# Edge scores of a graph attention layer: four partial scores per head from TensorE instead of two, without the joining step on VectorE

### What is the reference?

```
diff  = hr_dst - hr_src
score = s_src + s_dst + einsum('hed,hd->he', diff, a_dif)
      + einsum('hed,hd->he', abs(diff), a_abs)
      + einsum('hed,hd->he', hr_src * hr_dst, a_prd)
alpha = leaky_relu(score, negative_slope=0.2)
m     = segment_max(alpha, src)
ex    = exp(alpha - m[src])
att   = ex / segment_sum(ex, src)[src]
```

### Which lines change?

The joining instruction and its semaphore go. `head_weight` holds one set of columns for each of the four chunks, and TensorE multiplies each chunk into its own strip of 32 columns: four matmuls in the source where there were two. The fourth strip takes no source terms, so its matmul starts a fresh sum. Four strips are copied and stored where there were three, and the softmax loads five parts and adds four times. Its fifth part takes the buffer of the second, and its load waits for the add that used that buffer.

```diff
-                for i in range(KF // 2):
-                    ins = v.tensor_scalar(head_weight[:, i, :], head_sum[:, :], minus_prd[:, 2 * i + 1:2 * i + 2], None, ALU.mult)
+                for c in range(KF):
+                    ins = v.tensor_scalar(head_weight[:, c, :], head_sum[:, :], minus_prd[:, c:c + 1], None, ALU.mult)
...
-                for c in range(PARTS):
+                for c in range(STRIPS):
                     sp.dma_start(scores[c * HEADS:(c + 1) * HEADS, n * 2 * GE:(n + 1) * 2 * GE],
                                  score[u % BUFS][c * STRIP:c * STRIP + HEADS, :]).then_inc(score_out[u % BUFS], 16)
...
-                ins.then_inc(product_set, 1)
-                dve.wait_ge(product_set, n + 1)
-                ins = v.scalar_tensor_tensor(of_chunk[1], of_chunk[0], chunk_ratio[:, i:i + 1], of_chunk[1], ALU.mult, ALU.add)
                 ins.then_inc(z_set, 1)
...
-                    for i in range(KF // 2):
-                        strip = ps_heads[u % 2][i * STRIP:(i + 1) * STRIP, :]
-                        ins = nc.tensor.matmul(strip, head_weight[:, i, :], z[pair % PAIRS][:, 2 * i + 1, :, :].rearrange("p i e -> p (i e)"), start=False, stop=True, skip_group_check=True)
+                    for c in range(KF):
+                        strip = ps_heads[u % 2][c * STRIP:(c + 1) * STRIP, :]
+                        ins = nc.tensor.matmul(strip, head_weight[:, c, :], z[pair % PAIRS][:, c, :, :].rearrange("p i e -> p (i e)"), start=c >= PARTS, stop=True, skip_group_check=True)
...
-                    keep_use(use_of(n // 2), PARTS * STRIP, 2 * GE)
+                    keep_use(use_of(n // 2), STRIPS * STRIP, 2 * GE)
...
-        score_parts = (alpha[:, :], from_right[:, :], from_left, weights.rearrange("p c i h -> p (c i h)"))
+        score_parts = (alpha[:, :], from_right[:, :], from_left, weights.rearrange("p c i h -> p (c i h)"), from_right[:, :])
...
             for k, part in enumerate(score_parts):
                 if k == 2:
                     sp.wait_ge(scores_in[1], 16)
+                if k == STRIPS:
+                    sp.wait_ge(part_used, 1)
...
-            for k in range(1, PARTS + 1):
+            for k in range(1, STRIPS + 1):
                 dve.wait_ge(scores_in[0], 16)
                 dve.wait_ge(scores_in[k], 16)
                 link(v.tensor_tensor(score_parts[0], score_parts[0], score_parts[k], ALU.add))
+                if k == 1:
+                    dve.sem_inc(part_used, 1)
```

More of the change, by code:

```diff
@@ L45 @@
 PARTS = 3
+STRIPS = KF
 EW = F + HEADS
@@ L207, in sort_and_project @@
         head_i, head_f, head_sum = sb("head_i", [P, 1], I32), sb("head_f", [P, 1]), sb("head_sum", [P, STRIP])
-        corner, chunk_ratio, head_weight = vectors["corner"], vectors["chunk_ratio"], vectors["head_weight"]
+        corner, head_weight = vectors["corner"], vectors["head_weight"]
         vectors_in = sem("vectors_in")
@@ L507, in weigh_vectors @@
                 link(v.tensor_scalar(minus_prd[:, :], prd[:, :], -0.5, None, ALU.mult))
-                by_pair = prd[:, :].rearrange("p (i x) -> p i x", x=2)
-                link(v.reciprocal(chunk_ratio[:, :], by_pair[:, :, 1]))
-                link(v.tensor_tensor(chunk_ratio[:, :], chunk_ratio[:, :], by_pair[:, :, 0], ALU.mult))
-                for i in range(KF // 2):
-                    ins = v.tensor_scalar(head_weight[:, i, :], head_sum[:, :], minus_prd[:, 2 * i + 1:2 * i + 2], None, ALU.mult)
+                for c in range(KF):
+                    ins = v.tensor_scalar(head_weight[:, c, :], head_sum[:, :], minus_prd[:, c:c + 1], None, ALU.mult)
             def normalize(t, done):
@@ L933, in score_edges @@
         score = sbs("score", [P, 2 * GE])
-        corner, chunk_ratio, head_weight = vectors["corner"], vectors["chunk_ratio"], vectors["head_weight"]
+        corner, head_weight = vectors["corner"], vectors["head_weight"]
         ps_w = [ps(f"ps_w{m}", [P, KF, GE]) for m in range(TURNED)]
         ps_heads = [ps(f"ps_heads{h}", [P, 512]) for h in range(2)]
-        zero_scores = sb("zero_scores", [(PARTS + 1) * HEADS, GE])
+        zero_scores = sb("zero_scores", [(STRIPS + 1) * HEADS, GE])
         zeros_set, zeros_out = sem("zeros_set"), sem("zeros_out")
@@ L943, in score_edges @@
         turned, abs_set = sem("w_turned"), sem("abs_set")
-        product_set, z_set, summed = sem("product_set"), sem("z_set"), sem("summed")
+        z_set, summed = sem("z_set"), sem("summed")
         score_kept = sem("score_kept")
@@ L960, in stores_before @@
         def stores_before(use):
-            return sum(HEADS if u % (SET_PAIRS + 1) == SET_PAIRS or u == USES - 1 else PARTS for u in range(use % BUFS, use, BUFS))
+            return sum(HEADS if u % (SET_PAIRS + 1) == SET_PAIRS or u == USES - 1 else STRIPS for u in range(use % BUFS, use, BUFS))
         def ends_set(n):
@@ L994, in _ @@
                     for h in range(HEADS):
-                        sp.dma_start(scores[PARTS * HEADS + h, k * SET * GE:(k * SET + size) * GE].rearrange("(t e) -> t e", e=P),
+                        sp.dma_start(scores[STRIPS * HEADS + h, k * SET * GE:(k * SET + size) * GE].rearrange("(t e) -> t e", e=P),
                                      score[u % BUFS][h * SET * GROUP:(h * SET + size) * GROUP, 0:P]).then_inc(score_out[u % BUFS], 16)
@@ L1147, in softmax_weights @@
         ps_t = [ctx.enter_context(nc.psum_tensor(f"ps_weight_t{h}", [P, BATCH, P], F32)) for h in range(2)]
-        scores_in = [sem(f"scores_in{k}") for k in range(PARTS + 1)]
+        scores_in, part_used = [sem(f"scores_in{k}") for k in range(STRIPS + 1)], sem("part_used")
         link_s, ends_set, ends_out, pieces_in = sem("softmax_link"), sem("ends_set"), sem("ends_out"), sem("pieces_in")
@@ L2011, in program @@
     tab_x, tab_r = dram("token_rows_in", [N, F]), dram("residual_rows", [N, F])
-    scores, carry = dram("scores", [(PARTS + 1) * HEADS, EP]), dram("carry", [2 * P, 4])
+    scores, carry = dram("scores", [(STRIPS + 1) * HEADS, EP]), dram("carry", [2 * P, 4])
     with ExitStack() as ctx:
@@ L2029, in program @@
         vectors = {"corner": marks.enter_context(nc.sbuf_tensor("corner", [P, KF], F32)),
-                   "chunk_ratio": marks.enter_context(nc.sbuf_tensor("chunk_ratio", [P, KF // 2], F32)),
-                   "head_weight": marks.enter_context(nc.sbuf_tensor("head_weight", [P, KF // 2, STRIP], F32))}
+                   "head_weight": marks.enter_context(nc.sbuf_tensor("head_weight", [P, KF, STRIP], F32))}
         mix = {"k_max": marks.enter_context(nc.sbuf_tensor("k_max", [P, 2], F32)), "bv_col": marks.enter_context(nc.sbuf_tensor("bv_col", [P, KF], F32)),
```

### Where does the old version spend its time?

The page is one execution under the profiler, slowest core; times in us unless marked ns, Lnnn a source line. Parts: engine busy times, 40 slices in busy tenths (PEclk is TensorE's granted clock), DMA queues, the critical chain, the costliest instruction groups (busy, mean ns, idle before and its releaser), DMA issues. The chain is left out here.

```text
span 2627.8 us, 44312 instructions
## 1 busy us (share of the span) xinstructions
PE 2244.5 (85%) x12782; PEld 1616.8 (62%) x12782; DVE 1926.3 (73%) x2911; ACT 1072.5 (41%) x2424; POOL 1599.2 (61%) x1551
## 2 busy tenths in 40 slices
PE   3898868999999999999960588888999888768897
PEld 3555547777777777777740466666666665554343
DVE  7799966777777777777778677877777777774222
ACT  1333324454545545454540444444444444423121
POOL 2233327777777777777730477777777777711343
PEclk7899989999999999999985799999999999989999
DMA  5111228888888888888852577777777777754342
GB/s 173 36 53 50 56 58 228 227 223 221 224 228 223 220 228 225 218 229 225 221 179 96 168 219 218 222 224 211 218 223 222 223 216 213 214 216 146 103 128 88
DMA packets 174359, 480.32 MB, mean 183 GB/s; under 512 B 38718, under 2 KB 57118, under 8 KB 172221
## 3 DMA queue, kind: packets, MB, share of 16 engines
q0 software_dynamic: 115920, 383.18, 52.7%
q1 hardware_dynamic: 44054, 68.54, 8.3%
q10 hardware_dynamic: 14166, 25.77, 3.3%
HBM read 433.89 MB, written 45.42 MB: 182 GB/s over the span
## 5 line engine op out<-in xcount | busy, mean ns | idle before, releaser
L1010 POOL DMA_INDIRECT rows_v<-target_rows,edge_dst x664 | 749.1, 1128 | 212.4 <-issue 163.7
L1311 POOL DMA_INDIRECT rows_e<-message_rows,edge_dst x664 | 632.2, 952 | 328.2 <-issue 191.6
L1403 PE MATMUL ps_sum<-messages,node_onehot 128*125 128x260 f32 x2656 | 646.6, 394 | 120.3 <-issue 62.8
L1403 PEld LDWEIGHTS ps_sum<-messages,node_onehot 128*125 128x125 f32 x2656 | 487.1, 190 | 284.2 <-issue 137.7
L1033 DVE SCALAR_TENSOR_TENSOR w_abs<-w_abs,corner 128x512 f32<-128x512 f32 x664 | 468.8, 748 | 199.0 <-ACT w_abs L1096 199.0
L1096 ACT ACTIVATE w_abs<-ps_w 128x1024 f32<-128x1024 f32 x332 | 340.1, 1024 | 481.2 <-PE ps_w L1057 477.8
L1057 PE MATMUL ps_w<-source_onehot_t,edge_space 125*128 125x256 bf16 x3984 | 491.0, 273 | 0.0
L1325 DVE TENSOR_TENSOR messages<-rows_e,ps_beside 128x1040 f32<-128x1040 f32 x332 | 409.1, 1232 | 78.3 <-DMA rows_e<-message_rows,edge_dst 77.2
L1057 PEld LDWEIGHTS ps_w<-source_onehot_t,edge_space 125*128 x3984 | 389.4, 98 | 43.5
L1052 PEld LDWEIGHTS ps_w<-ident,rows_v 128*128 128x128 f32 x2656 | 295.6, 141 | 122.7 <-issue 103.1
L1052 PE MATMUL ps_w<-ident,rows_v 128*128 128x128 f32 x2656 | 352.4, 276 | 17.2 <-DMA rows_v<-target_rows,edge_dst 17.2
(11 more groups left out here) (397 smaller groups left out, 2256.1 us busy)
## 6 DMA issues: line engine op xcount, KB each, us to landing
edge_ids<-local_ids ACTq DMA_DIRECT2D x83, 250.0 KB
rows_v<-target_rows,edge_dst POOLq DMA_INDIRECT x664
rows_e<-message_rows,edge_dst POOLq DMA_INDIRECT x664, 3.8
up_t<-in_up_dram SPq DMA_DIRECT2D x4, 2048.0 KB, 18.1
scores<-score SPq DMA_DIRECT2D x498, 16.0 KB
edge_space<-scores SPq DMA_DIRECT2D x2, 2688.0 KB, 12.1
scores<-score SPq DMA_DIRECT2D x328, 8.0 KB
message_rows<-row_e SPq DMA_DIRECT2D x20, 253.9 KB
```

Of the source, the lines that this page charges most:

```text
L1010: nc.gpsimd.indirect_dma_start(rows[q][:, j, :], None, tab_v, bass.IndirectOffsetOnAxis(ap=edge["dst"][:, tile:tile + 1], axis=0)).then_in ...
L1311: nc.gpsimd.indirect_dma_start(rows[q][:, j, :], None, tab_e, bass.IndirectOffsetOnAxis(ap=edge["dst"][:, tile:tile + 1], axis=0)).then_in ...
L1403: ins = nc.tensor.matmul(ps_sum[q % SUMS][:, half, 0:HALF], onehot[q % MARKS][:, j, :], messages[q % BUFS][:, j, half * HALF:(half + 1) * ...
```

### How long did it take before?

| | before |
|---|---|
| median of 3 runs | 2630.08 us (2626.53 to 2631.08) |
| span of the profiled execution | 2627.8 us |
| TensorE matmul busy | 2244.5 us, 85% |
| VectorE busy | 1926.3 us, 73% |
| GpSimd busy | 1599.2 us, 61% |
| ScalarE busy | 1072.5 us, 41% |
| stores of strips, 16 KB each | 498 |

### What was predicted before the run?

The prediction took TensorE to bound the scores, busy 498.8 of 500 us. It summed 2630 + 17 for added matmul starts + 7 for the softmax's fifth part to about 2654 us, range 2632 to 2720 us.

### Did it help?

The edit hardly moved the run time (+0.37%).

The changed kernel takes 2641.34 us (median of 5 runs, 2638.25 to 2641.36), against 2630.08 us before (also of 5 runs): a ratio of 1.0037, 95% interval 1.0025 to 1.0049, or 9.7 us slower (6.6 to 12.9).

What follows compares the result with a forecast made beforehand.

Steps and rivals of the forecast that it cites:

- the joining work taken from VectorE: In the scores: 752 ns less VectorE work in each of 332 groups, some 250 us, off the path, gives nothing back.
- The hidden gain of 33 us: In the scores: shorter VectorE work removes a delay hidden in TensorE's busy time, 0.2 us a pair, 2621 us; faster 0.10.
- Four strips of columns work at the same time: TensorE's strip matmuls in the scores: four strips overlap as two do, so a pair pays only four more instruction starts.
- The case that the prediction warned of: TensorE in the scores: only two strips run at a time, some 140 to 175 us more; chance one in six.
- The four extra instructions of a pair: TensorE's strip matmuls in the scores: starting four more instructions costs 0.1 us a pair, 17 us over 166 pairs.
- The fourth store and the wider copy: In the scores: storing and copying four strips lies off the path and adds no time.
- one add at the pace of its loads: In the serial softmax: a fifth part adds one load and one add, 6 to 8 us, say 7.

### Why was the prediction wrong?

Main cause of the outcome: the softmax adds a fifth part on VectorE, on a chain with nothing beside it. With that fifth load and add alone in the kernel before, the time rose by 6.0 us (ratio 1.0023, 1.0013 to 1.0034). With them taken out of the changed kernel, it came to 2631.23 us, 1.0006 of the kernel before (0.9997 to 1.0016), instead of 2641.34 us.

The prediction was slower, 2654 us, 24 us above the kernel before; measured were 9.7 us by the ratio of the runs, 11.3 by the medians. The direction held, and the time lies in the range of 2632 to 2720 us, but the size was more than twice too large. By steps:

- TensorE bounds the scores, so the joining work taken from VectorE gives nothing back. This held. With only the joining taken out of the kernel before, the time was 1.0001 of it (0.9991 to 1.0010), though VectorE was busy 259.10 us in 500 instead of 387.95. The hidden gain of 33 us that was named as the strongest way to the other side isn't there.
- Four strips of columns work at the same time, as two did. This held. The strip matmuls of a pair take 1.06 us from the first start to the last end in four strips and 1.91 us when the same matmuls share two strips; that kernel took 2769.21 us (one run), 139.7 us more than the kernel before. The case that the prediction warned of, in which only two strips run at a time, was priced at 140 to 175 us; it did not come about, and two matmuls sharing a strip cost about its lower end.
- The four extra instructions of a pair cost 0.1 us, 17 us in all. **This is the step that failed: the term was mis-sized.** In 500 us of the scores a pair's strip matmuls are busy 1.065 us, against 1.053 before. Over the first 161 pairs, ahead of the drain, they take 922.7 us from the first start to the last (416.8 to 1339.5), and 920.6 in the kernel before, with its joining or without: 2.1 us over 160 pairs, 13 ns a pair instead of 100. The start of the softmax moved by 2.5 us, later copies and stores included, in both kernels with four strips. The estimate had no row behind it, but the starts stand in the trace of before. Windows at the start of one pair's burst, of the strip matmuls alone, first before, then changed (length, matmul busy and instructions in flight in brackets, the same of the weight loads, clock, DMA share and GB/s):

```profile
606.51:606.54 0.03, 0.03 (x2) 0.03 (x2) 1.00 1.11 139
607.00:607.03 0.03, 0.03 (x4) 0.03 (x4) 1.00 0.35 139
```

A matmul is two instructions here, and each strip's first go in one round, each strip's second in another. Before, the two of a round start 6 to 7 ns apart; in the changed kernel the four start at 0, 6, 13 and 20 ns. The second round begins 453 ns after the first in both, so only its two added starts lengthen the pair.

- The fourth store and the wider copy are off the path. This held in the steady scores, where SyncE's queue waits 570.2 us for ScalarE's copies between 400 and 1368 us, and a copy of a pair takes 0.58 us with four strips as with three. At the end the queue issues its last 24 stores without a pause and the softmax waits for them; of the 2.5 us by which it begins later, TensorE's slower pace makes 2.1, and about 0.4 us is left for this.
- The softmax pays one add at the pace of its loads, 6 to 8 us. This held: 6.7 us more from its first instruction to the first use of the carry (76.9 to 83.6 us). Of the two parts of that term only the add weighs: the kernel before with the add alone is at 1.0023 (1.0014 to 1.0033), with the load alone at 0.9998 (0.9988 to 1.0007).

With the 17 us replaced by 2.5, the sum is 2630 + 2.5 + 6.7, about 2639 us. The last 2 us to the median stay open: 0.7 us lies between the first use of the carry and the first gather of messages, a stage which is equal in both kernels and where TensorE's granted clock was 0.50 in the changed kernel and 0.66 to 0.82 for 15 us before, and the gathers of messages, also equal, differ by up to 1.2 us from kernel to kernel.

The Trainium skill, page "TensorE: Matmul & The Clock Gate", section "Measured speedup vs the span model", puts the span of matmuls packed into separate tiles of the array at the duration of one and about 4 ns for each further tile. An estimate by that figure, for two more strips in a round, is 8 ns a pair or 1.3 us. This case's trace agrees in kind, as an added strip costs a start and not a matmul, but a start takes 6 to 7 ns here, 13 ns a pair and 2.1 us, and the measurement decides.

### What carries over to other kernels?

Work taken from an engine is worth what its consumer waited for it: 250 us less on VectorE gave nothing while TensorE was full, and the price appeared where the partial results are added, in a serial stage where the further add, 5.76 us long, cost 6.0 us. In this kernel matmuls with 32 output columns were cheap when each had its own strip (1.06 us for the eight instructions) and dear when two shared one (1.91 us), so ask whether instructions are in flight together, not how many there are. An estimate for "a few more starts" should come from starts in the trace.

### What did the runs show of the hardware?

GpSimd's gathers in the scores became shorter when VectorE's joining instruction went, with nothing else changed. The gathers of 500 us, first the kernel before (minimum, median and maximum in ns):

```profile
L1010 POOL DMA_INDIRECT rows_v<-target_rows,edge_dst x350: 942/1145/1417, 399.3 to 898.9; - x175
```

and the kernel before without its joining:

```profile
L1010 POOL DMA_INDIRECT rows_v<-target_rows,edge_dst x351: 940/946/1447, 399.9 to 899.1; - x176
```

The median fell from 1145 to 946 ns, and no time came of it, since TensorE sets the pace. Within the trace of the kernel before, the gathers of that stretch fall into two kinds: the 258 that overlap a joining instruction take 948 to 1417 ns, median 1147, and the 91 that overlap none take 942 to 950 ns, 82 of them beside one of VectorE's multiplications. So a gather is lengthened while the joining runs beside it. The joining reads two chunks of `w_abs`, and the multiplications, which stayed, name one chunk for both inputs; whether this is the difference that matters, no run here shows. The Trainium skill, page "SBUF — State Buffer", section "Who interferes with whom", says that a VectorE instruction with two SBUF inputs contends with a GpSimd instruction that reads SBUF, and not with one that only writes it. A gather here reads its row numbers from SBUF (`edge_dst`), so the longer gathers beside the joining fit that; the multiplications have two inputs as well, and beside them alone the gathers stay at 942 to 950 ns.

The other surprise is how the end of the scores is set: counted from the first strip matmul, TensorE finished 1.7 us earlier without the joining and the softmax began only 0.2 us earlier, behind SyncE's issue of the last stores.
